# Moving the scaling and rounding of two quantized linears to ScalarE in a decoder-layer kernel

**Profiler page.** One profiled execution on the slowest core, in us unless ns is written; L12 is line 12 of the kernel. 1 busy time (PEld: TensorE's weight loads), 2 busy tenths in 40 slices (PEclk: granted clock), 3 DMA queues, 4 the chain that ended last, 5 costly groups with the idle time before them and its releaser, 6 DMA issues.

```text
span 534.7 us, 9436 instructions; the slowest of 8 cores (527.1 to 534.7 us)
## 1 busy us (share of the span) xinstructions
PE 438.4 (82%) x3278; PEld 307.8 (58%) x3278; DVE 348.1 (65%) x536; ACT 237.0 (44%) x312; POOL 86.0 (16%) x99
## 2 busy tenths in 40 slices
PE   0585999999897924253469899999999999999997
PEld 0454666565564423122249758587785858768583
DVE  2672668888865767977825866848386684848432
ACT  0566756555434332122126655635364563535310
POOL 5235444444430001221100000000000000000000
PEclk9997799999997965656559999999999999999999
DMA  5936647353358830220203585747658474863001
GB/s 139 285 107 148 151 124 152 90 171 90 80 134 260 269 142 0 79 78 1 80 0 100 174 266 169 237 133 255 206 164 270 143 246 129 255 213 120 1 0 40
DMA packets 59775, 76.23 MB, mean 143 GB/s; under 512 B 6544, under 2 KB 43920, under 8 KB 59344
## 3 DMA queue, kind: packets, MB, share of 16 engines
q1 hardware_dynamic: 58576, 75.51, 47.0%
q10 hardware_dynamic: 1152, 0.12, 0.2%
HBM read 70.50 MB, written 0.92 MB: 134 GB/s over the span
## 4 chain that ended last, share of the span: by engine, by line
PE 65%; DVE 14%; issue 8%; ACT 7%; DMA 3%; SPq 1%; DVEq 1%; POOL 1%; ACTq 0%; POOLq 0%
PE ps L1232 18%; PE ps L1233 18%; PE ps L1234 18%; PE ps L1388 4%; DMA dtb_bc<-in_dt_bias 2%; DMA room<-decays 1%; PE ps L1375 1%; PE ps L1372 1%; DVE workb L968 1%; DVE cacc L873 1%; PE ps L1450 1%; DVE st L834 1%; DVE workb L1195 1%; ACT L681 1%; DVE spread_c L1101 1%
## 5 line engine op out<-in xcount | busy, mean ns | idle before, releaser
L1232 PE MATMUL ps<-bT,win 128*128 128x256 bf16 x256 | 71.1, 278 | 1.7 <-DVE cT L1160 1.7
L1232 PE MATMUL ps<-bT,worka 128*128 128x256 bf16 x256 | 69.8, 273 | 2.0 <-DVE gs L1212 2.0
L1233 PE MATMUL ps<-cT,win 128*128 128x256 bf16 x256 | 71.0, 277 | 0.0
L1234 PE MATMUL ps<-bT,win 128*128 128x256 bf16 x256 | 71.0, 277 | 0.0
L1233 PE MATMUL ps<-cT,worka 128*128 128x256 bf16 x256 | 69.8, 273 | 0.0
L1234 PE MATMUL ps<-bT,workb 128*128 128x256 bf16 x256 | 69.8, 273 | 0.0
L1212 DVE TENSOR_TENSOR gs<-cacc,ps 128x512 f32<-128x512 f32 x32 | 21.8, 681 | 61.7 <-ACT cacc L806 61.7
L798 ACT ACTIVATE xn<-gs 128x512 bf16<-128x512 f32 x32 | 20.1, 630 | 59.0 <-DVE gs L1212 57.1
L806 ACT ACTIVATE cacc<-ps 128x512 f32<-128x512 f32 x32 | 18.8, 587 | 60.7 <-PE ps L1234 60.7
L1195 DVE TENSOR_TENSOR workb<-room,worka 128x1024 bf16<-128x1024 f32 x32 | 37.4, 1221 | 3.4 <-ACT worka L646 3.3
L1215 DVE TENSOR_TENSOR spread_c<-gs,xn 128x512 bf16<-128x512 f32 x32 | 22.1, 692 | 26.8 <-ACT xn L798 26.8
(11 more groups left out here) (272 smaller groups left out, 980.3 us busy)
## 6 DMA issues: line engine op xcount, KB each, us to landing
room<-in_downT SPq DMA_DIRECT2D x32, 512.0 KB, 5.1
room<-in_gateT SPq DMA_DIRECT2D x29, 512.0 KB, 4.7
room<-in_upT SPq DMA_DIRECT2D x29, 512.0 KB, 5.0
room<-in_winT SPq DMA_DIRECT2D x4, 1024.0 KB, 18.1
spread_c<-cums SPq DMA_DIRECT2D x16, 256.0 KB, 5.0
room<-decays SPq DMA_DIRECT2D x64, 64.0 KB, 2.4
et<-spread SPq DMA_DIRECT2D x8, 448.0 KB
wst<-in_woutT SPq DMA_DIRECT2D x8, 256.0 KB, 6.7
```

The costliest lines, as they stand in the source:

```text
L1232: nc.tensor.matmul(dst, wh, mh, start=first, stop=False)
L1233: nc.tensor.matmul(dst, wh, ml, start=False, stop=False)
L1234: return nc.tensor.matmul(dst, wl, mh, start=False, stop=last)
```

**Starting point.**

- measured, median of 3: 535.93 us (534.75 to 556.28)
- profiled execution: 536.27 us, span of its slowest core 534.7 us
- spans of the 8 cores: 527.1 to 534.7 us
- busy share: PE 82%, DVE 65%, ACT 44%, POOL 16%
- smoothing vector known (end of the reciprocal): 210.14 us (lin 0), 249.81 us (lin 1)
- first product of lin 0 used by VectorE: 238.25 us
- products of lin 1 used by VectorE: 263.04 us
- expert loop, first matmul: 274.20 us

**Task.**

```python
def smooth_quant_linear(x, w):            # EPS = 1e-6, QMAX = 127
    amax_x, amax_w = max(abs(x), axis=0), max(abs(w), axis=0)
    s = maximum(sqrt(maximum(amax_x, EPS) / maximum(amax_w, EPS)), EPS)
    xs, ws = x / s, w * s
    x_scale = maximum(max(abs(xs), axis=-1, keepdims=True), EPS) / QMAX
    w_scale = maximum(max(abs(ws), axis=-1, keepdims=True), EPS) / QMAX
    x_q = clip(round(xs / x_scale), -QMAX, QMAX)
    w_q = clip(round(ws / w_scale), -QMAX, QMAX)
    return x_q @ w_q.T * x_scale * w_scale.T

def quantized_expert(z):
    gate, up = split(smooth_quant_linear(z, guw), 2, axis=-1)
    return smooth_quant_linear(silu(gate) * up, dw)
```

**Change tried.**

- ScalarE multiplies by the inverse scale and adds the rounding constant, with the weights ahead of the tokens, and subtracts the constant for the weights. VectorE subtracts it for the tokens (`less_magic`).
- The clamp to +-127 is done on the transposed bf16 tiles, in the copy out of PSUM (`clamped`).
- The smoothing vector is spread over partitions in slices of 128 columns, one PSUM bank each as far as they go, and VectorE multiplies slice by slice. The spreading starts before the reciprocal. Transposes and products have more banks.
- One-element activations (`spare`) load ScalarE's table for Silu, and then the one for Ln, ahead of use. The residual's selection of own tiles moves behind the transposes, and GpSimd's six pieces wait for other events.

```diff
@@ -244,6 +245,11 @@
         def norm_bank(tt):
             return (4, 6, 7, 1)[tt]
+
+
+        SM_BANK, SR_BANK, WSC_BANK = (0, 1, 2, 5), (3, 4, 6, 6), 7
+        TURN_BANK = {"w": (0, 1, 2, 5), "x": (3, 4, 0, 1)}
+        QM_BANK = (6, 7, 2, 5)
...
@@ -606,12 +615,18 @@
             for m in range(6, PIECES):
                 pool.wait_ge(w_low_first, m)
-                if m in (6, 7):
+                if m == 6:
                     pool.wait_ge(sbp, 1)
-                if m in (8, 9):
-                    pool.wait_ge(qt, 1)
-                if m in (10, 11):
-                    pool.wait_ge(sbp, 3)
+                if m == 7:
+                    pool.wait_ge(wsr, 1)
+                if m == 8:
+                    pool.wait_ge(qm, 1)
+                if m == 9:
+                    pool.wait_ge(qm, 3)
+                if m == 10:
+                    pool.wait_ge(sbp, 2 * KD + 1)
+                if m == 11:
+                    pool.wait_ge(z3r, TH)
                 pool.wait_ge(w_high, m + 1)
                 nc.gpsimd.tensor_tensor(place(gul, dnl, 0, m), stage(m), place(guh, dnh, 0, m),
                                         ALU.subtract).then_inc(w_low_first, 1)
...
@@ -745,37 +760,39 @@
             root(slice(TH, TT), 4)
             weight_high(9)
-            PARTS = 2 * TT
             for lin in range(2):
                 n = 2 if lin else KD
                 w = IQ if lin else D
+                tiles = TH if lin else TT
                 wn, xv = (w2nat, avs) if lin else (wnat, zn)
-                turns = TURNS[lin]
-
-                def rounded(g):
-
-                    what, t = turns[g]
-                    act.wait_ge(qi, PARTS * lin + g + 1)
-                    v, q = (xv, qx) if what == "x" else (wn, qw)
-                    nc.scalar.activation(q[:, t, 0:w], v[:, t, :], ACT.Copy, bias=-MAGIC).then_inc(qr, 1)
                 act.wait_ge(smooth_in, lin + 1)
                 own.link(nc.scalar.activation(sq0[:, 0:n], ra[:, 0:n], ACT.Ln))
                 nc.scalar.activation(sq0[:, 0:n], sq0[:, 0:n], ACT.Exp, scale=0.5).then_inc(smooth_out, 1)
-                if lin == 0:
-                    weight_high(10)
-                    weight_high(11)
-                rounded(0)
+
+
+                act.wait_ge(wsi, lin + 1)
+                for t in range(TT):
+                    ins = nc.scalar.activation(wn[:, t, :], wn[:, t, :], ACT.Copy, bias=MAGIC, scale=rw_[:, t:t + 1])
+                own.link(ins)
+                for t in range(TT):
+                    nc.scalar.activation(qw[:, t, 0:w], wn[:, t, :], ACT.Copy, bias=-MAGIC).then_inc(qrw, 1)
                 act.wait_ge(wsp, lin + 1)
                 if lin:
                     act.wait_ge(hr, TT)
-                nc.scalar.activation(wscb, ps[:, 0 if lin else 2, :], ACT.Copy).then_inc(wsb, 1)
-                for g in range(1, len(turns)):
-                    rounded(g)
+                nc.scalar.activation(wscb, ps[:, WSC_BANK, :], ACT.Copy).then_inc(wsb, 1)
+                act.wait_ge(xsi, lin + 1)
+                for t in range(tiles):
+                    nc.scalar.activation(xv[:, t, :], xv[:, t, :], ACT.Copy, bias=MAGIC,
+                                         scale=rx[:, t:t + 1]).then_inc(qa, 1)
                 if lin == 0:
+                    nc.scalar.activation(spare[:], ones, ACT.Silu)
+                    weight_high(10)
+                    weight_high(11)
                     for tt in range(TT):
                         act.wait_ge(hr, tt + 1)
                         nc.scalar.activation(sg[:, tt % 2, :], hq[:, tt % 2, 0:IQ], ACT.Silu).then_inc(sgr, 1)
+                    nc.scalar.activation(spare[:], ones, ACT.Ln)
...
@@ -1056,68 +1074,76 @@
                 nc.vector.scalar_tensor_tensor(out=ra[:, 0:n], in0=axm[:, 0:n], scalar=QEPS,
                                                in1=awr[:, KD:] if lin else awr[:, 0:KD],
                                                op0=ALU.max, op1=ALU.mult).then_inc(smooth_in, 1)
+                if lin:
+                    half_picked = own.mark(nc.vector.tensor_scalar(avs, av[:, 0:TH], which[:, 0:1], None, ALU.mult))
                 dve.wait_ge(smooth_out, lin + 1)
                 link(nc.vector.reciprocal(sr[:, 0:n], sq0[:, 0:n]))
                 link(nc.vector.tensor_tensor(sr[:, 0:n], sr[:, 0:n], ra[:, 0:n], ALU.mult))
                 link(nc.vector.tensor_tensor(sm[:, 0:n], sr[:, 0:n], sq0[:, 0:n], ALU.add))
-                link(nc.vector.tensor_scalar(sm[:, 0:n], sm[:, 0:n], 0.5, QEPS, ALU.mult, ALU.max))
+                nc.vector.tensor_scalar(sm[:, 0:n], sm[:, 0:n], 0.5, QEPS, ALU.mult, ALU.max).then_inc(sbr, 1)
+                dve.wait_ge(sbr, 2 * lin + 1)
                 nc.vector.reciprocal(sr[:, 0:n], sm[:, 0:n]).then_inc(sbr, 1)
-
-                dst, src = (avs, av) if lin else (acc, xc)
-                link(nc.vector.tensor_scalar(dst, src[:, 0:TH], which[:, 0:1], None, ALU.mult))
-                picked = own.mark(nc.vector.scalar_tensor_tensor(out=dst, in0=src[:, TH:], scalar=which[:, 1:2],
-                                                                 in1=dst, op0=ALU.mult, op1=ALU.add))
-
-                dve.wait_ge(sbp, 2 * lin + 1)
+                if lin:
+                    own.wait(half_picked)
+                    picked = own.mark(nc.vector.scalar_tensor_tensor(out=avs, in0=av[:, TH:], scalar=which[:, 1:2],
+                                                                     in1=avs, op0=ALU.mult, op1=ALU.add))
+
                 dve.wait_ge((ld_wnat, ld_w2nat)[lin], 16)
-                own.wait(picked)
-                for t in range(TT):
-                    ins = nc.vector.tensor_tensor(wn[:, t, :], wn[:, t, :], ps[:, 2 if lin else 0, 0:w], ALU.mult)
-                w_smooth = own.mark(ins)
-                dve.wait_ge(sbp, 2 * lin + 2)
-                for t in range(tiles):
-                    ins = nc.vector.tensor_tensor(xv[:, t, :], xv[:, t, :], ps[:, 5 if lin else 1, 0:w], ALU.mult)
-                x_smooth = own.mark(ins)
-                own.wait(w_smooth)
-                w_max = own.mark(nc.vector.tensor_reduce(wsc[:], wn[:, :, :], AX.X, ALU.max, apply_absolute_value=True))
-                own.wait(x_smooth)
-                x_max = own.mark(nc.vector.tensor_reduce(xsc[:, 0:tiles], xv, AX.X, ALU.max,
-                                                         apply_absolute_value=True))
-                own.wait(w_max)
+                for k in range(n):
+                    dve.wait_ge(sbp, 2 * KD * lin + k + 1)
+                    c = slice(k * P, (k + 1) * P)
+                    ins = nc.vector.tensor_tensor(wn[:, :, c], wn[:, :, c], ps[:, SM_BANK[k], 0:P].unsqueeze(1
+                                                                                  ).to_broadcast([P, TT, P]), ALU.mult)
+                link(ins)
+                link(nc.vector.tensor_reduce(wsc[:], wn[:, :, :], AX.X, ALU.max, apply_absolute_value=True))
                 nc.vector.tensor_scalar(wsc[:], wsc[:], QEPS, 1.0 / QMAX, ALU.max, ALU.mult).then_inc(wsr, 1)
-                own.wait(x_max)
-                x_scale = own.mark(nc.vector.tensor_scalar(xsc[:, 0:tiles], xsc[:, 0:tiles], QEPS, 1.0 / QMAX,
-                                                           ALU.max, ALU.mult))
                 dve.wait_ge(wsr, lin + 1)
-                w_inv = own.mark(nc.vector.reciprocal(rw_[:], wsc[:]))
-                own.wait(x_scale)
-                x_inv = own.mark(nc.vector.reciprocal(rx[:, 0:tiles], xsc[:, 0:tiles]))
-                own.wait(w_inv)
-                own.wait(x_inv)
-
-                for v, r, k in ((wn, rw_, TT), (xv, rx, tiles)):
-                    for t in range(k):
-                        ins = nc.vector.tensor_scalar(v[:, t, :], v[:, t, :], r[:, t:t + 1], -QMAX, ALU.mult, ALU.max)
-                    link(ins)
-                    for t in range(k):
-                        nc.vector.tensor_scalar(v[:, t, :], v[:, t, :], QMAX, MAGIC, ALU.min, ALU.add).then_inc(qi, 1)
-
-                for g, (what, t) in enumerate(TURNS[lin]):
+                nc.vector.reciprocal(rw_[:], wsc[:]).then_inc(wsi, 1)
+
+                if lin:
+                    own.wait(picked)
+                for k in range(n):
+                    dve.wait_ge(sbp, 2 * KD * lin + n + (KD if k >= 2 else k + 1))
+                    c = slice(k * P, (k + 1) * P)
+                    ins = nc.vector.tensor_tensor(xv[:, :, c], xv[:, :, c], ps[:, SR_BANK[k], k // 3 * P:(k // 3 + 1) * P].unsqueeze(1
+                                                                               ).to_broadcast([P, tiles, P]), ALU.mult)
+                link(ins)
+                link(nc.vector.tensor_reduce(xsc[:, 0:tiles], xv, AX.X, ALU.max, apply_absolute_value=True))
+                link(nc.vector.tensor_scalar(xsc[:, 0:tiles], xsc[:, 0:tiles], QEPS, 1.0 / QMAX, ALU.max, ALU.mult))
+                nc.vector.reciprocal(rx[:, 0:tiles], xsc[:, 0:tiles]).then_inc(xsi, 1)
```

(93 more changed lines are left out.)

**Forecast.** Between about 208 and 272 us, VectorE and short hand-overs were taken to bound the kernel, each linear being one chain. Savings of 9.2 + 1.3 + 2.9 = 13.4 us from 535.9 gave 522.5 us, range 519 to 526.5.

**Outcome.** Faster: a run takes 2.3% less time than it did.

The changed kernel takes 522.36 us (522.34 to 524.23, median of 4 runs) beside 535.34 for the kernel before on the same chip. The ratio of the two is 0.9771, 95% interval 0.9750 to 0.9792, which is 12.3 us less. The slowest core's span is 520.8 us in the profiled execution.

The account below looks back on a forecast made before the run.

Parts of the forecast that it names:

- 10.0 us sooner: First linear: inverse scales known about 0.9 us sooner, weights scaled on ScalarE; first product at 228.2 instead of 238.25 us.
- 945 and 848 ns a tile: First linear, kernel before: VectorE's scaling and clamping time per token tile, beside GpSimd's pieces, from 222.50 us.
- The load of the Ln table: Chain between the two linears: ScalarE's table load of 1.28 us stood there and goes as well.
- The selection of own tiles adds 1.5 us between the products, and the Silu table load leaves: 9.2 remain.: First linear, between its products: selection adds 1.5 us, Silu load leaves; of the 10.0 us gain 9.2 remain.
- The second linear was to gain 2.9 us: Second linear, 6.7 us from 256.37 to its products at 263.04: 0.8 us sooner at the scales, 2.1 behind them.
- The third table load lies under TensorE's work and gives nothing.: Listed with the second linear: a further early table load, hidden under TensorE's work, with no gain.
- The expert loop was to move forward whole: Expert loop, TensorE's own and at full clock from its start: savings in the linears' chain move it forward whole.
- The feared turn to a slower kernel: Expert loop: half clock for its first 30 us costs 15 us, giving 537.5 us; slower by over 2% had chance 0.02.

**Why the prediction was right in its time and wrong in two of its terms.**

The main cause of the gain is that the chain of the two quantized linears, in which TensorE mostly waits, became 11.0 us shorter (65.9 to 54.9 us from the column maxima to the expert loop, mean of eight cores) out of 12.3 us for the whole kernel (535.3 to 522.4 us, ratio 0.9771). Nearly all of it was won in the first linear, where the first product comes after 19.5 us in place of 30.1. The largest part of this, 4.5 us, is ScalarE's scaling of the weights beside VectorE's smoothing of the tokens. Three things make up most of the 10.6 us, each shown by a kernel of its own:

- With the scaling, clamping and rounding put back on VectorE in the changed kernel, the first product comes 4.5 us later and the kernel takes 529.3 us. With the weights-first order undone and ScalarE's work kept, it comes 4.1 us later, and the kernel takes 529.8 us. These are two sides of one gain: ScalarE's 4.8 us of weight passes are free only while VectorE has the tokens to smooth.
- With GpSimd's two weight pieces moved out of the token passes and nothing else changed, the kernel before takes 531.6 us, and the first product comes 3.7 us sooner. VectorE's passes over four token tiles fell from 3.54 and 3.16 us to 1.67 and 1.43; in each of them one tile of the four had been held, for 2.35 and 2.15 us in place of 0.48 and 0.41. A third of the gain in this stretch is the end of a collision, not less work on the path.
- With four banks for the transposes in place of two, and nothing else, the first product comes 1.7 us sooner (533.8 us).

4.5, 3.7 and 1.7 are 9.9 of 10.6. The rest is close to the 0.7 us by which the token scales are known sooner (the inverse scale ends 14.2 us behind the column maxima before, 13.5 after). Three changes act there, none tried by itself: smoothing in slices, spreading the vector before the reciprocal, and moving away the residual's selection of own tiles, which took VectorE 2.0 us between the vector and the smoothing. The parts come from kernels built on either side of the change, but they add up: the changed kernel with all its scaling back on VectorE still has the first product 6.1 us sooner than the kernel before, which is 3.7, 1.7 and 0.7.

Point by point:

- The first product was to come 10.0 us sooner. It came 10.6 us sooner; the sum held, with VectorE's copies and subtractions at 0.33 us of pace where 0.45 was assumed. Its reading of the old token passes as 945 and 848 ns a tile was wrong: three tiles of four ran at 0.47 and 0.41 us, and one was held by GpSimd. The new path has no such pass on VectorE, so the sum came out all the same, but 3.7 of its 10 us could be had without moving any work.
- The load of the Ln table, 1.28 us between the linears, was to go whole. It did: VectorE's wait for the square root fell from 1.97 to 0.70 us, and the load done ahead in the kernel before, along with that of Silu, brought 1.8 us (533.9 us). The Trainium skill, "ScalarE: Activation LUTs", section "What ACT_TABLE_LOAD costs", gives about 1283 ns for a load; the trace has 1.28 us for each.
- "The selection of own tiles adds 1.5 us between the products, and the Silu table load leaves: 9.2 remain." This step, a loss of 0.8 us behind the first product, failed: 3.0 us were lost. The sum left out GpSimd. The change makes piece 9 wait for the third product, so that it runs from 229.38 to 231.64 us, and VectorE's product of the gate and up halves, which reads two operands from SBUF, takes 2.33 us in place of 0.42. With piece 9 moved away that instruction took 0.42 us and the stretch 2.4 us less, which leaves a loss of 0.7, near the forecast. Yet the kernel took 521.8 us, no clear gain, since piece 10 then held an instruction of four elements for 1.92 us.
- The second linear was to gain 2.9 us. It gained 2.5: 2.1 behind the scales, as forecast, and 0.5 in place of 0.8 up to them, where an instruction of four elements had been held by GpSimd for 0.78 us in place of 0.17. The step to the loop behind it grew by 0.4 us, at an idle step in the last inverse root on VectorE; it is there wherever ScalarE does the scaling and gone where VectorE does, and why it stays open.
- "The third table load lies under TensorE's work and gives nothing." This failed too. TensorE waits once for VectorE in the loop's first 30 us, 2.0 us before and 1.5 after. In the four kernels that load the table ahead of the loop (the changed kernel and three variants of it) it waits 1.5 to 1.6 on every core, in the four that do not 2.0 to 2.1. Without the early load ScalarE's first result in the loop is 1.3 us late, and VectorE's weight pieces queue up behind it. The clock goes with this: 0.4 to 1.4 us behind the end of the wait of 2.0 us it fell to its half again on 19 of the 32 cores of the four kernels without the load, for 3.4 us each time, and behind the wait of 1.5 us on none of 32. The 19 are the cores whose first stretch at the half clock had lasted 2.7 to 4.4 us; on the other 13 it had lasted 4.8 to 5.9. With the load, 14 cores had a first stretch of 2.7 to 4.4 us, and no second one. This load was not tried by itself. By these rows an estimate of its worth in the changed kernel, where six cores of eight had a first stretch of 2.7 to 4.0 us, is 0.5 us of wait and six eighths of 1.7 us of clock, 1.8 us in all.
- The expert loop was to move forward whole, "now at the full clock from its start". It did move, and got 1.3 us shorter (260.5 to 259.2). But TensorE starts it at the half clock in both kernels, for 5.0 us before and 3.8 after on the mean of the cores. Half of that difference is 0.6 us, the shorter wait is 0.5, and the second fall of the clock, which one core of eight had before and none after, is 0.2: together 1.3. The same three terms give the loops of all eight kernels within 0.1 us (261.5 us with the tables ahead alone, where all cores have the second fall). The 0.6 can't be put down to the change, since variants of the changed kernel start the loop with 4.0 to 5.4 us of half clock; the other 0.7 goes with the early load.

The time was hit in part since errors cancel: 3.0 us more were lost than forecast (2.2 behind the first product, 0.4 in the second linear, 0.4 behind it), and 1.9 more were found (0.6 up to the first product, 1.3 in the loop). The gain was 12.3 us where 13.4 had been forecast; that 522.4 stands so near to 522.5 is luck, as the forecast also started from 535.9 us. The feared turn to a slower kernel, 30 us of half clock in the loop, did not come.

On who holds whom, the cases read in these traces agree: tensor_scalar from SBUF to SBUF and products of two SBUF operands were held while GpSimd ran; products with one operand in PSUM (four in 2.48 us under piece 6) and reductions (2.27 us over four tiles, under a piece and clear of one) were not. This is what the Trainium skill, "SBUF — State Buffer", section "Who interferes with whom", has: VectorE and GpSimd share a pair of ports as an exclusive lock, taken by two-port modes and, against a GpSimd instruction that reads SBUF, by two SBUF inputs.

**What to carry to other kernels.**

Before work is moved off a slow engine, compare its passes with twins of the same shape: four tiles in 3.54 us beside four in 1.67 were a collision, which one changed wait removed. A mean hides it; the longest of the four, 2.35 us, shows it. When a pass goes to a second engine, order the first one's work so that the second has its input while the first is still needed elsewhere; undoing the order cost about as much as undoing the move. And when a co-running engine's pieces are placed anew, look at what each of them now meets: an event that is early enough is not yet a free slot.

**What the runs showed of the hardware beyond what was expected.**

- The hold does not depend on size: an instruction on 128x4 elements took 1.92 us in place of 0.17 beside a GpSimd piece of 2.12 us, and one on 128x256 took 2.33 in place of 0.42. Each ended within 0.3 us of the piece's end. GpSimd itself lost little (2.26 to 2.39 us in place of 2.13).
- The half clock at the start of the loop lasted 2.7 to 6.1 us over the cores of all kernels, with no link to the change that could be shown.
- Some 26 us into the loop, a wait of TensorE of 2.0 us was followed by 3.4 us at the half clock on 19 of 32 cores, which costs 1.7 us, and a wait of 1.5 us on none of 32. So a little more waiting may cost more than itself; the wait was not varied alone.
